# Token loads and output stores on ScalarE's queue, eight row buffers, a later row split, and row lookups at group ends

**Trace summary.** One profiled execution on the slowest core, in us unless ns is written; L12 is line 12 of the kernel. 1 busy time (PEld: TensorE's weight loads), 2 busy tenths in 40 slices (PEclk: granted clock), 3 DMA queues, 4 the chain that ended last, 5 costly groups with the idle time before them and its releaser, 6 DMA issues.

```text
span 1670.3 us, 32641 instructions
## 1 busy us (share of the span) xinstructions
PE 1556.0 (93%) x10304; PEld 1423.5 (85%) x10304; DVE 1032.3 (62%) x3547; ACT 776.9 (47%) x2213; POOL 573.1 (34%) x852
## 2 busy tenths in 40 slices
PE   5499999999999999999999999999999999889995
PEld 5489988988898888889888988988898898778984
DVE  6766765665655556555656655565655556667676
ACT  1345554554444444444444444444444455445542
POOL 2766102322333232432333242323334222325432
PEclk9999999999999999999999999999999999989998
DMA  6394532000000000000000000000000011225556
GB/s 246 105 305 138 149 112 97 20 1 1 14 14 20 8 23 4 27 14 14 14 14 20 7 24 10 20 8 20 14 14 20 22 46 31 68 70 156 168 183 226
DMA packets 70879, 102.95 MB, mean 62 GB/s; under 512 B 9149, under 2 KB 58173, under 8 KB 70717
## 3 DMA queue, kind: packets, MB, share of 16 engines
q1 hardware_dynamic: 48252, 56.75, 11.3%
q0 software_dynamic: 12672, 34.69, 6.1%
q10 hardware_dynamic: 9792, 9.44, 1.6%
HBM read 58.56 MB, written 42.28 MB: 60 GB/s over the span
## 4 chain that ended last, share of the span: by engine, by line
PE 74%; DVE 12%; issue 5%; ACT 3%; POOL 2%; DMA 2%; SPq 1%; DVEq 0%; POOLq 0%; ACTq 0%
PE bank L492 16%; PE bank L493 15%; PE bank L494 15%; PE bank L653 6%; PE bank L671 5%; PE bank L660 5%; PE bank L652 3%; PE bank L672 3%; DMA lo_plain<-x_carry 2%; POOL area L1536 2%; PE bank L538 2%; ACT area L884 1%; PE bank L515 1%; PE bank L505 1%; PE bank L568 1%
## 5 line engine op out<-in xcount | busy, mean ns | idle before, releaser
L1536 POOL TENSOR_TENSOR area<-area,rsum 128x128 f32<-128x128 f32 (+1 forms) x512 | 248.7, 506 | 768.4 <-DVE rsum L1325 768.2
L770 ACT ACTIVATE area<-bank 128x512 f32<-128x512 f32 (+1 forms) x528 | 282.9, 538 | 421.2 <-PE bank L494 241.6
L492 PE MATMUL bank<-wall_hi,xhi 128*128 128x256 f32 (+2 forms) x1088 | 357.5, 329 | 4.9 <-DVE xlo L1198 4.3
L884 ACT ACTIVATE area<-area,nmax 128x128 f32<-128x128 f32 (+1 forms) x512 | 228.2, 447 | 276.0 <-DVE nmax L1319 275.9
L1331 DVE COPY area<-bank 128x384 f32<-128x384 f32 x256 | 142.5, 557 | 313.7 <-PE bank L660 311.7
L493 PE MATMUL bank<-wall_lo,xhi 128*128 128x256 f32 (+2 forms) x1088 | 322.6, 297 | 0.0
L494 PE MATMUL bank<-wall_hi,xlo 128*128 128x256 f32 (+2 forms) x1088 | 319.5, 294 | 0.0
L1319 DVE CUSTOM_DVE_ANT_0 area<-bank,causal 128x128 f32<-128x128 f32 (+1 forms) x512 | 162.6, 355 | 109.6 <-PE bank L653 106.6
L492 PEld LDWEIGHTS bank<-wall_hi,xhi 128*128 128x128 f32 (+1 forms) x1088 | 207.3, 191 | 11.7 <-issue 9.8
L492 PE MATMUL bank<-xhi,wall_hi 128*128 128x512 f32 x512 | 213.1, 416 | 2.5 <-DVE xlo L1302 2.5
L493 PEld LDWEIGHTS bank<-wall_lo,xhi 128*128 128x128 f32 (+1 forms) x1088 | 209.7, 193 | 0.1
(11 more groups left out here) (162 smaller groups left out, 2841.2 us busy)
## 6 DMA issues: line engine op xcount, KB each, us to landing
lo_plain<-ffn_w_dram SPq DMA_DIRECT2D x16, 608.0 KB, 7.5
lo_plain<-x_carry SPq DMA_DIRECT2D x72, 129.0 KB
area<-x_slots SPq DMA_DIRECT2D x72, 128.0 KB
y_rows<-area ACTq DMA_DIRECT2D x36, 256.0 KB, 2.9
resid<-x_dram SPq DMA_DIRECT2D x8, 512.0 KB, 7.1
lo_plain<-qk_w_dram SPq DMA_DIRECT2D x8, 512.0 KB, 5.7
hi_plain<-y_tokens SPq DMA_DIRECT2D x8, 512.0 KB, 5.4
lo_plain<-y_tokens SPq DMA_DIRECT2D x8, 512.0 KB, 5.0
```

Source lines behind the costliest of these rows:

```text
L492: mm(out_, a_hi, b_hi, start=start, stop=False, **kw)
L770: copy = lambda o, i: nc.scalar.activation(o, i, ACT.Copy)
L884: nc.scalar.activation(prob[b][:, cs], prob[b][:, cs], ACT.Exp, bias=nmax[:, b, i:i + 1], scale=-1.0, accum_out=psum_e[:, b, i:i + 1]).the ...
L1536: p.tensor_tensor(prob[b][:, cs], prob[b][:, cs], rsum[:, b, i:i + 1].to_broadcast([P, w]), ALU.mult).then_inc(norm_done, 1)
```

**Old kernel.**

| | value |
|---|---|
| median of 3 runs | 1674.44 us (1673.98 to 1675.26) |
| the profiled execution, its own time | 1672.47 us |
| span of the profiled execution | 1670.3 us |
| TensorE matmul busy | 1556.0 us, 93% |
| VectorE busy | 1032.3 us, 62% |
| ScalarE busy | 776.9 us, 47% |
| GpSimd busy | 573.1 us, 34% |
| chain that ended last | TensorE 74%, VectorE 12%, issue 5%, ScalarE 3%, DMA 2% |
| TensorE busy, 1480 to 1520 us | 38.11 of 40 us, granted clock 1.00, DMA share 0.45 |
| TensorE busy, 1560 to 1600 us | 36.57 of 40 us, granted clock 0.91, DMA share 0.50 |
| TensorE busy, 1600 to 1640 us | 35.04 of 40 us, granted clock 0.96, DMA share 0.70 |
| TensorE busy, 1640 to 1671 us | 13.65 of 31 us, granted clock 0.78, DMA share 0.66 |

**Reference program.**

```python
x = x + 0.5 * ffn(layernorm(x), gate_up_proj, down_proj, router_w)
x = x + attn(layernorm(x), W_K, W_Q, W_V, W_O)
x = x + 0.5 * ffn(layernorm(x), gate_up_proj, down_proj, router_w)

def ffn(h, gate_up_proj, down_proj, router_w):
    probs = softmax(h @ router_w.T)                      # 8 experts
    vals, idx = top_k(probs, 2); vals = vals / vals.sum()
    for e in range(8):
        gate, up = split(h @ gate_up_proj[e].T)
        out += combine[:, e] * ((silu(gate) * up) @ down_proj[e].T)

def attn(x, W_K, W_Q, W_V, W_O):                         # per head i
    k, q, v = x @ W_K[i].T, x @ W_Q[i].T, x @ W_V[i].T
    z = softmax(mask(q @ k.T) / sqrt(128)) @ v
    out += z @ W_O[:, i].T
```

**Change tried.** Four things change. The loads of token blocks and the stores of the output in the second expert layer are issued by ScalarE behind the copy of result i-2, at other tile numbers, instead of by SyncE between its row loads. The rows of that layer go into a ring of eight buffers with a semaphore each, at another place of `lo_plain`, and the first row load waits for 12 of the last group's heads to be done instead of 10. VectorE's `x_split` of the next group stands behind the second `add_out`, the row sums and `zlo` of the head. The five VectorE steps that find the result rows of the next group (`rows_find`, `rows_out`) stand behind heads 0 and 1 of a group instead of behind heads 2 and 3.

```diff
@@ -60,8 +60,8 @@
 CHUNK_ORDER = (0, 7, 1, 2, 3, 4, 5, 6)
 CHUNK_HEADS = (5, 7, 8, 10, 12, 14)
 ADD_AT = 49
-TOKENS_AT = (47, 48, 56, 60, 64, 68)
-OUT_AT = (57, 61, 65, 69)
+TOKENS_AT = (45, 46, 54, 58, 62, 66, 70)
+OUT_AT = (54, 58, 62, 66, 70)
 
 
 UP_COLS = 2 * FH
@@ -75,11 +75,14 @@
 QK_CHUNK = 1024
 QK_CHUNKS = QK_COLS // QK_CHUNK
 WALL_COLS = QK_COLS + FFN_COLS
+FFN_AT = (QK_COLS, 0)
+VO_AT = QK_COLS
 ROW = D + 2
+RING = 8
+TOKENS_COL = VO_AT + 2 * VO_CHUNK - 512
+CARRY_AT = TOKENS_COL + 2 * GC
 PLANE_COLS = WALL_COLS + 2 * TILES
 TRASH = 8 * P
-FFN_AT = (QK_COLS, 0)
-VO_AT = QK_COLS
 SPARE_AT = VO_AT + VO_COLS + GT
 NEED_LEVELS = (((range(1, 3),), (range(1, 5, 3),)),
                ((range(4, 8, 3),), (range(4, 7, 2), range(7, 9))))
@@ -233,12 +236,11 @@
         area = sb("area", [P, 4224], F32)
         spans_at = spans_first[:].rearrange("p (i j) -> p i j", i=3)
         xin = [[area[:, i * D:(i + 1) * D] for i in range(UNROLL)],
-               [plain[1][:, VO_AT + 4 * VO_CHUNK + i * ROW:VO_AT + 4 * VO_CHUNK + (i + 1) * ROW] for i in range(UNROLL)]]
+               [plain[1][:, CARRY_AT + i * ROW:CARRY_AT + (i + 1) * ROW] for i in range(RING)]]
         hid = [area[:, 1024 + i * FH:1024 + (i + 1) * FH] for i in range(4)]
         y_sb = [area[:, 1728 + i * D:1728 + (i + 1) * D] for i in range(UNROLL)]
         y_pair = [area[:, 1728 + 2 * i * D:1728 + 2 * (i + 1) * D].rearrange("p (t d) -> p t d", t=2) for i in range(2)]
-        tail_at = VO_AT + 2 * VO_CHUNK
-        got_tokens = [[plain[s][:, tail_at + c * GC:tail_at + (c + 1) * GC].rearrange("p (t d) -> p t d", d=D) for c in range(2)] for s in range(2)]
+        got_tokens = [[plain[s][:, TOKENS_COL + c * GC:TOKENS_COL + (c + 1) * GC].rearrange("p (t d) -> p t d", d=D) for c in range(2)] for s in range(2)]
         mv_all = area[:, 3776:3776 + 2 * ALLT].rearrange("p (t c) -> p t c", c=2)
         rstd_all = area[:, 3840:3840 + ALLT]
         first_at = [area[:, 2752 + i * D:2752 + (i + 1) * D] for i in range(4)]
@@ -300,6 +302,7 @@
         add_step, rows_step = sem("add_step"), sem("rows_step")
         s_got, s_got_first = sem("s_got"), sem("s_got_first")
         s_got_tail = [[sem(f"s_got_tail{i}_{c}") for c in range(2)] for i in range(2)]
+        s_carry = [sem(f"s_carry{i}") for i in range(RING)]
         s_tokens = [sem(f"s_tokens{i}") for i in range(UNROLL)]
         carried_done, target_done, trash_done = sem("carried_done"), sem("target_done"), sem("trash_done")
         q_done, k_done, v_done = sem("q_done"), sem("k_done"), sem("v_done")
@@ -401,25 +404,15 @@
                     sp.dma_start(x_carry[bass.ds(end, P), :].rearrange("p (a d) -> p a d", a=2), zero_row).then_inc(s_zero, 16)
 
             def load_rows(f, i, row):
-                n = f * MT + i
-                if not early(n, UNROLL):
-                    sp.wait_ge(xt_done, n - UNROLL + 1)
-                if f == 1 and i >= UNROLL:
-                    sp.wait_ge(target_done, i - UNROLL + 1)
-                sp.dma_start(xin[f][i % UNROLL], (x_slots, x_carry)[f][bass.ds(row, P), :]).then_inc(s_xin[i % UNROLL], 16)
-
-            def load_tokens(g):
-                tokens_stored(sp, enough(g))
-                if g >= 2:
-                    sp.wait_ge(add_step, 2 * TILES * (G + g - 1))
-                for c in range(2):
-                    r0 = TRASH + c * B * S + g * GT
-                    sp.dma_start(got_tokens[g % 2][c], y_tokens[r0:r0 + GT, :].rearrange("(t p) d -> p t d", p=P)).then_inc(s_got_tail[g % 2][c], 16)
-
-            def store_out(g):
-                sp.wait_ge(add_step, 2 * TILES * (G + g + 1))
-                sp.dma_start(out[g * GT:(g + 1) * GT, :].rearrange("(t p) d -> p t d", p=P),
-                             resid[:, g * GC:(g + 1) * GC].rearrange("p (t d) -> p t d", t=TILES)).then_inc(s_out, 16)
+                if f == 0:
+                    if i >= UNROLL:
+                        sp.wait_ge(xt_done, i - UNROLL + 1)
+                    sp.dma_start(xin[0][i % UNROLL], x_slots[bass.ds(row, P), :]).then_inc(s_xin[i % UNROLL], 16)
+                else:
+                    if i >= RING:
+                        sp.wait_ge(xt_done, MT + i - RING + 1)
+                        sp.wait_ge(target_done, i - RING + 1)
+                    sp.dma_start(xin[1][i % RING], x_carry[bass.ds(row, P), :]).then_inc(s_carry[i % RING], 16)
 
             def ffn_tiles(f):
 
@@ -446,10 +439,6 @@
                     if f == 0 and i == MT - 3:
                         sp.wait_ge(xnt_ps_done, la_pair(0) + 2)
                         sp.dma_start(raw_first, vo_w[:, 0:VO_CHUNK]).then_inc(s_raw_vo[0], 16)
-                    if f == 1 and i in TOKENS_AT:
-                        load_tokens(TOKENS_AT.index(i))
-                    if f == 1 and i in OUT_AT:
-                        store_out(OUT_AT.index(i))
             load_x(0)
             for dst, src in ((ident[:], ident_c), (rank_w[:], rank_c), (causal[:], mask_c), (wr[:], router_w), (iota[:], iota_c)):
                 sp.dma_start(dst, src).then_inc(s_const, 16)
@@ -474,12 +463,8 @@
                 load_ffn(1, c)
                 if c == 4:
                     tile_list(1, 0)
-            sp.wait_ge(wo_done, 2 * ((G - 1) * NH + 10))
+            sp.wait_ge(wo_done, 2 * ((G - 1) * NH + 12))
             ffn_tiles(1)
-            for g in range(len(OUT_AT), G):
-                store_out(g - 0)
-                if g + 2 < G and g + 2 >= len(TOKENS_AT):
-                    load_tokens(g + 2)
             sp.wait_ge(s_out, 16 * G)
 
 
@@ -531,11 +516,15 @@
             def turn(f, i, u):
 
                 n = f * MT + i
-                pe.wait_ge(s_xin[u], 16 * (n // UNROLL + 1))
+                if f == 0:
+                    pe.wait_ge(s_xin[u], 16 * (i // UNROLL + 1))
+                else:
+                    pe.wait_ge(s_carry[i % RING], 16 * (i // RING + 1))
+                x = xin[0][u] if f == 0 else xin[1][i % RING]
                 if not early(n, 2):
                     pe.wait_ge(tlo_done, n - 1)
                 for k in range(KT):
-                    last = nc.tensor.transpose(turn_ps[u % 2][:, k * P:(k + 1) * P], xin[f][u][:, k * P:(k + 1) * P], ident[:])
+                    last = nc.tensor.transpose(turn_ps[u % 2][:, k * P:(k + 1) * P], x[:, k * P:(k + 1) * P], ident[:])
                 last.then_inc(xt_done, 1)
 
             w_at = [[pe.alloc_register(f"w_at{s}_{u}") for u in range(UNROLL)] for s in range(2)]
@@ -841,6 +830,19 @@
                 act.wait_ge(y_done, f * MT + i + 2)
                 act.dma_start(y_rows[i * P:(i + 2) * P, :].rearrange("(t p) d -> p t d", p=P), y_pair[u // 2]).then_inc(s_y[u // 2], 16)
 
+            def load_tokens(g):
+                tokens_stored(act, enough(g))
+                if g >= 2:
+                    act.wait_ge(add_step, 2 * TILES * (G + g - 1))
+                for c in range(2):
+                    r0 = TRASH + c * B * S + g * GT
+                    act.dma_start(got_tokens[g % 2][c], y_tokens[r0:r0 + GT, :].rearrange("(t p) d -> p t d", p=P)).then_inc(s_got_tail[g % 2][c], 16)
+
+            def store_out(g):
+                act.wait_ge(add_step, 2 * TILES * (G + g + 1))
+                act.dma_start(out[g * GT:(g + 1) * GT, :].rearrange("(t p) d -> p t d", p=P),
+                             resid[:, g * GC:(g + 1) * GC].rearrange("p (t d) -> p t d", t=TILES)).then_inc(s_out, 16)
+
             def last_route(i):
 
                 q, r = lr_pair(G - 1), RB + G - 1
@@ -866,6 +868,10 @@
                         result(f, i - 2, (u - 2) % UNROLL)
                     if f == 1:
                         last_route(i)
+                        if i in TOKENS_AT:
+                            load_tokens(TOKENS_AT.index(i))
+                        if i in OUT_AT:
+                            store_out(OUT_AT.index(i))
                     if f == 0 and i in (61, 63):
                         xnt_copy(la_pair(0) + (i - 61) // 2, (i - 61) // 2, (logits_done, RB * RP))
                 hidden_hi(f, MT - 1, UNROLL - 1)
@@ -875,6 +881,11 @@
                 result(f, MT - 1, UNROLL - 1)
                 if f == 0:
                     store(f, MT - 2, 2)
+                else:
+                    for g in range(len(OUT_AT), G):
+                        store_out(g)
+                        if len(TOKENS_AT) <= g + 2 < G:
+                            load_tokens(g + 2)
 
 
             def exps(H, b):
@@ -1191,7 +1202,7 @@
 
             def target_of(i, u):
 
-                v.tensor_scalar(target[:, i % 8:i % 8 + 1], xin[1][u][:, D:D + 1], trash[:, i % 8:i % 8 + 1], None, ALU.max).then_inc(target_done, 1)
+                v.tensor_scalar(target[:, i % 8:i % 8 + 1], xin[1][i % RING][:, D:D + 1], trash[:, i % 8:i % 8 + 1], None, ALU.max).then_inc(target_done, 1)
 
             def rows_lo(f, i, u):
                 dve.wait_ge(thi_done, f * MT + i + 1)
@@ -1347,8 +1358,6 @@
                     probs_out(H - 1, 1)
                 if new:
```

(14 more changed lines are left out.)

**Effect.** The kernel now needs 1.7% less time.

The kernel after takes 1646.35 us (median of 4 runs, 1645.1 to 1648.49), the kernel before 1674.85 us in the runs beside it. The ratio is 0.9828 with a 95% interval of 0.9811 to 0.9845: about 28.5 us less. The forecast was 1655 us, with a range from 1647 to 1666 us.

A forecast was written before the change was run, and what follows sets the result against it. TensorE was taken to bound attention, VectorE the end of the second expert layer. From 1674.4 us, minus 8 (split), 3 (lookups) and 11 (row loads), plus 2 (ScalarE's issues), gave about 1655 us after rounding up for contention, range 1647 to 1666.

The forecast's parts named there:

- The lookups: In attention, perhaps a third of TensorE's 10.4 us waiting for normalised probabilities belongs to the row lookups: 3 us back.
- routing work that stays: In attention, the rest of TensorE's 10.4 us wait for normalised probabilities, not credited to the lookups.
- The mechanism named for the lookups: In attention, GpSimd waits for the row lookups ahead of a head's normalisation, and TensorE waits for normalised probabilities.
- The later row split: At seven attention group ends, TensorE waits 9.6 us for zlo; the output projection covers the moved split: 8 us back.
- The row loads: In the second expert layer, TensorE waits 12.0 us for row loads, 13 times; eight buffers take back 11 us.
- The worst cause: In the second expert layer, the worst row waits are where SyncE puts two token loads between row loads.
- five slow turns: Second expert layer, 1573.31 to 1588.28: five turns take 15.0 us, where even VectorE's pace would need 12.2.
- the clock is included: In the second expert layer, the 11 us taken back for row loads includes the clock.
- The charge of 2 us for ScalarE's issues: Second expert layer: two loads and a store per group burst, one issue up to 0.74 us on SyncE; 2 us added.
- The cap by VectorE's pace: At the second expert layer's end, VectorE's adds make a tile take 2.43 us, which caps the row-load gain.
- The tail: Behind the last tile, scatter, last token load, adds and store are unchanged.
- The forecast's slow case: ScalarE's copies late, VectorE waiting about 4 us in seven groups, split only moving its wait: about 1680 us; slower 0.02.

**Why the prediction was wrong in size, and where it was right.**

The main cause of the 28.5 us is the move of the five VectorE steps that find the next group's result rows. Moved alone from behind heads 2 and 3 to behind heads 0 and 1 of a group, they make the kernel 14.4 us faster (8.5 to 20.1; ratio 0.9914, 0.9880 to 0.9949), chiefly because GpSimd no longer stands for the row numbers ahead of a normalisation that TensorE needs. The eight row buffers alone give 8.7 us (4.4 to 12.9), the later row split alone 4.9 us, and ScalarE's issue of token loads and output stores alone nothing that can be measured. The forecast was 1655 us in a range from 1647 to 1666, and 1646.35 us was measured. The direction was right; one term was far off, another was too high, and the cause behind a third was misread.

- **The lookups, forecast as 3 us, were worth 14.4 us. This is the step that failed.** The forecast took TensorE's listed wait for normalised probabilities (10.4 us) as the ceiling and gave the lookups a third of it, with no reason for the third; the rest it called routing work that stays. With the lookups moved alone that wait fell to 1.6 us, with the routing work where it was, so nearly all of it belonged to the lookups. And the listed wait was no ceiling, for two reasons. It was read from 360 us on, while attention begins at 250.7 us: over all of attention it is 12.7 us, and 2.8 us with the lookups moved. And more is lost than is listed: set instruction by instruction against that kernel, the kernel before lost 1.56 us in the first group and about 2.06 us in each of six more (150.67 us a group for 148.61), 13.9 us together. In the third group the waits listed on that spot make 1.62 us (0.17, 0.20 and 1.25), where heads 2 to 4 became 2.33 us shorter with the whole change. The Trainium skill, in Perfetto Trace Analysis, "Summary: the profiler window per engine type", says that the end shown for a TensorE instruction is an estimate. That trace fits it, since 0.7 us was lost there that is listed neither as idle nor as a wait.
- **The mechanism named for the lookups was right for the larger share.** The forecast had GpSimd waiting for the row numbers ahead of a head's normalisation. In the kernel before it stands for them seven times, 40.9 us in all. In the third group the normalisation starts 4.0 us after its row sums are there, and at the product behind it 1.42 to 1.48 us are lost in each group, 10.2 us of about 14. The other 3.9 us are lost one head earlier, where VectorE's lookup steps stand, in all but the first group together with the row statistics of another group; that this is VectorE's own time is argued, not shown. Taking GpSimd's wait away isn't enough if the work stays close by. With all five steps behind head 2 that wait and its 10.2 us are gone, but 8.0 us are lost just ahead of it (0.6 before), TensorE waits 8.3 us for VectorE's copy of the turned probabilities in place of 2.4 (from 360 to 1430 us), and the kernel gains 3.3 us (0.8 to 5.7). Behind heads 0 and 1 the steps make hardly a new wait: TensorE's waits for that copy, over all of attention, are 6.4 us for 6.1.
- **The later row split, forecast as 8 us, was worth 4.9 us (2.3 to 7.5), a term sized too high.** Its mechanism was right: the split hides behind the output projection. But the step took 8 of the 9.6 us of TensorE's wait for `zlo` as the split's. Moved alone, it shortened each of seven waits from 1.36 to 0.78 us, 4.1 us together. The rest is a serial path, ScalarE's copy of the sums (0.57 us) and VectorE's subtraction (0.69 us) behind the last product, with 0.60 us of scores to cover it.
- **The row loads, forecast as 11 us less 2 us for ScalarE's issues, came out right in size, in part by luck.** Ring and issue together gave 9.7 us (7.0 to 12.6). The worst cause was misread: SyncE's token loads between row loads were blamed. The ring alone, with that order unchanged, gave 8.7 us, and the issue from ScalarE with four buffers left 14.5 us of row waits and changed nothing (ratio 0.9996, 0.9981 to 1.0011). What was missing was lead. Worked out from the timelines of the kernel before: row loads were issued 3.7 us ahead of their turn in the median, because a load was issued at least 5.2 us after the turn of the tile four back began, and four tiles of 2.13 us take 8.5 us; the 13 turns that waited started 3.3 to 7.7 us behind their load's issue. In the kernel after the median is 12.1 us, and no turn waits for rows. The trace of the kernel before doesn't show when row loads land; nine of them in the kernel with the ring alone landed 2.0 to 6.9 us after their issue. The order in the queue still counts once there is a ring: its 7.3 us of row waits are all from tile 49 on, behind SyncE's token loads and stores. The forecast also held five slow turns (15.0 us) against VectorE's pace, 12.2 us, but VectorE's adds begin only at 1595.2 us in that trace; the turns just ahead take 2.13 us each, so that stall was about 4.3 us. Its remark that the clock is included held: the granted clock from 1560 to 1600 us was 0.91 before, with those stalls in it, and 1.00 in the kernel after.
- **The charge of 2 us for ScalarE's issues had the right mechanism.** With ring and issue together, 3.6 us of TensorE's waits for the low part of the turned rows stand right behind bursts of issues that delayed ScalarE's copy of those rows; in the kernel after it is 1.1 us, with ScalarE's issue alone 1.3 us. The price was read from too few rows: the forecast took 0.74 us as the longest issue of a token load on SyncE, and the whole trace has one of 1.03 us.
- **The cap by VectorE's pace was right.** The forecast let VectorE's pace, 2.43 us a tile, limit what the late tiles can gain. In the kernel after, late tiles take 2.36 to 2.51 us with VectorE busy 36.1 of 40 us, and no row load is in the chain.
- **The tail was forecast as unchanged**, and is: 22.9 us behind the last turn, for 22.1.
- **The slower side didn't come about.** The forecast's slow case had VectorE waiting about 4 us for tokens in each of seven groups and the split merely moving its wait. VectorE waited 3.7 us in all for token loads, twice, and the split at its new place made no new wait. That case was also summed wrongly: it took back the split's 8 us although the split was to give nothing, and comes to 1688 us, not 1680.

The second layer alone is no good measure of its part of the change. From first to last turn it took 179.3 us in the kernel before and 175.8, 180.8 and 183.8 us in three more kernels whose code for it is the same, 182.4 with ScalarE's issue alone, 171.1 with the ring, 170.5 with ring and issue, and 167.1 in the kernel after, whose code for it is the same as with ring and issue together. The last 3 us are within that spread; 2.5 of them are how much less TensorE waits behind bursts of issues there (1.1 us for 3.6).

**What to carry to other kernels.**

A wait listed for the busiest engine isn't a ceiling for what a change upstream of it can give. Where the work repeats (heads, groups), take the distance between equal instructions in an undisturbed and a disturbed round, and multiply by the number of rounds: one small delay of 2 us was worth 14 here. The instruction at which the loss first shows also tells which delay it was, where a run that moves two things at once does not. And a window for the waits must hold every round. Before a whole wait is credited to the one operation that is moved, add up what else still stands between producer and consumer.

When loads come late, ask first how far ahead they may be issued, and only then what stands between them in the queue: here a deeper ring worked alone, and a free queue alone did nothing.

**What the runs showed of the hardware.**

Issues of a token load took ScalarE 0.45 to 0.46 us in the median and up to 1.40 us (1.52 us with attention as before), where SyncE's took 0.44 to 0.53 us and up to 1.03 us in the kernel before. An output store took ScalarE up to 0.62 us in the kernel after, but once 2.70 us with ring and issue together and attention as before, and SyncE up to 0.51 us. One burst of the kernel after, on ScalarE's timeline:

```profile
1613.69 1.79 ACTq L839 DMA_DIRECT2D lo_plain<-y_tokens  x2
1615.52 0.62 ACTq L843 DMA_DIRECT2D out_dram<-resid  x1
1616.24 0.38 ACT L759 ACTIVATE xhi<-bank 128x256 fp32r<-128x256 f32 x1 [2.33 <-PE bank L527]
```

The two loads and the store stand ahead of the next row copy, and ScalarE counts as idle for 2.33 us there, since an engine that issues isn't counted as busy. TensorE then waits 1.06 us for that tile's low part, and the step of the chain at 1615.15 us takes 2.26 us where the next ones take 1.2: about 1 us for a burst that falls badly. Waits are paid there as well: ScalarE stood 2.7 us, in two waits, for VectorE's weighted sums, ahead of row copies that had nothing to do with them. The Trainium skill, in DMA: Bandwidth & Descriptors, "Anatomy of one DMA — SWDGE (gpsimd) path", says that any semaphore wait of a DMA happens on the issuing sequencer before dispatch. The trace agrees, by these 2.7 us, on ScalarE's queue.
